# Two raw buffers for w2, w1 split in halves, and up and down products interleaved by halves in an expert stage

## The diff under test

The raw w2 gets two buffers, and the loads of w1 and w2 of expert e are issued one after the other. The split of w1 is done in two halves, each after the Gelu of half an up product. The split of w2 moves from the beginning of a step to its end, behind the second output half. TensorE goes half an up product, the transposes, the down product of 128 rows, the other half, the other 128 rows. The first w2 is split on VectorE before the first rows are taken.

```diff
-        wraw2 = big[:, W1:WB]
+        wraw2 = big[:, 0:2 * W2].rearrange("p (e w) -> p e w", e=2)
...
+            def load_expert(e):
+                if e >= 2:
+                    sp.wait_ge(w1_lo, NP1 * (e - 1))
+                if e:
+                    sp.wait_ge(w1_loaded, 16 * e)
+                sp.dma_start(wraw1[:, e % 2, :], wexp[e, :, 0:W1]).then_inc(w1_loaded, 16)
+                if e >= 2:
+                    sp.wait_ge(w2_lo, e - 1)
+                if e:
+                    sp.wait_ge(w2_loaded, 16 * e)
+                sp.dma_start(wraw2[:, e % 2, :], wexp[e, :, W1:WB]).then_inc(w2_loaded, 16)
...
 # ScalarE
             def pair(s, u, i, has):
                 if has(1):
                     to_split = act.value_load(table(t_split, s + 1), min_val=0, max_val=E * E - 1)
+                for h in range(2):
+                    if has(1):
+                        with if_used(act, s + 1):
+                            gelu(s + 1, (u + 1) % 4, (2 * h, 2 * h + 1))
+                        with act.If(to_split % E > 0):
+                            split_w1(to_split % E, h)
+                    scale_low(s, u, h)
+                if has(1):
                     with act.If(to_split >= E):
                         e = to_split // E
                         split_w2(e, e % 2)
-                    with if_used(act, s + 1):
-                        gelu(s + 1, (u + 1) % 4)
-                    with act.If(to_split % E > 0):
-                        split_w1(to_split % E)
-                for h in range(2):
-                    scale_low(s, u, h)
...
 # VectorE
-            split_w1(0)
+            for h in range(2):
+                split_w1(0, h)
+            split_w2(0, 0)
...
             def pair(s, u, i, has):
                 if has(1):
                     to_split = dve.value_load(table(t_split, s + 1), min_val=0, max_val=E * E - 1)
-                    with dve.If(to_split >= E):
-                        e = to_split // E
-                        split_w2(e, e % 2)
-                    with if_used(dve, s + 1):
-                        low_part(s + 1, (u + 1) % 4)
-                    with dve.If(to_split % E > 0):
-                        split_w1(to_split % E)
-                if has(2):
-                    with if_used(dve, s + 2):
-                        take_rows(s + 2, (u + 2) % 4, has(4))
                 for h in range(2):
+                    if has(1):
+                        with if_used(dve, s + 1):
+                            low_part(s + 1, (u + 1) % 4, (2 * h, 2 * h + 1))
+                        with dve.If(to_split % E > 0):
+                            split_w1(to_split % E, h)
+                    if h == 0 and has(2):
+                        with if_used(dve, s + 2):
+                            take_rows(s + 2, (u + 2) % 4, has(4))
                     dve.wait_ge(low_made, 2 * s + h + 1)
...
+                if has(1):
+                    with dve.If(to_split >= E):
+                        e = to_split // E
+                        split_w2(e, e % 2)
...
 # TensorE
-            up(0, 0, 0)
+            up(0, 0, 0, 0)
             row_transposes(1, 1)
+            up(0, 0, 0, 1)
...
-                if has(1):
-                    with if_used(pe, s + 1):
-                        up(s + 1, (u + 1) % 4, e1)
-                if has(2):
-                    with if_used(pe, s + 2):
-                        row_transposes(s + 2, (u + 2) % 4)
-                down(s, u, e0)
+                for h in range(2):
+                    if has(1):
+                        with if_used(pe, s + 1):
+                            up(s + 1, (u + 1) % 4, e1, h)
+                            if h == 0 and has(2):
+                                with if_used(pe, s + 2):
+                                    row_transposes(s + 2, (u + 2) % 4)
+                    down(s, u, e0, h)
```

More of the change, by code:

```diff
@@ L329, in _ @@
             sp.wait_ge(pv_psum, TILES)
[L330 to L339, removed]
-                if e:
[L341 to L347, removed]
+            def load_expert(e):
+                if e >= 2:
+                    sp.wait_ge(w1_lo, NP1 * (e - 1))
+                if e:
+                    sp.wait_ge(w1_loaded, 16 * e)
[5 more added lines that the diff above has]
+                sp.dma_start(wraw2[:, e % 2, :], wexp[e, :, W1:WB]).then_inc(w2_loaded, 16)
+            load_expert(0)
+            sp.wait_ge(wts_made, 1)
+            sp.dma_start(rows[0:TOK, D:D + 2].rearrange("(t p) c -> p t c", p=P), wts[:, :, :],
+                         allow_slow_non_contiguous=True).then_inc(wts_stored, 16)
+            load_expert(1)
+            for u in range(2):
+                sp.wait_ge(xg_loaded[u], 32)
+            for e in range(2, E):
+                load_expert(e)
         @block.gpsimd
@@ L605, in _, with raw, split_w1 @@
             act.activation(r_e2[:, :], r_s[:, :], ACT.Exp).then_inc(r_exp, 1)
-            def split_w1(e):
+            def raw(w, e, cols):
+                return w[:, e % 2, cols] if isinstance(e, int) else w[:, bass.ds(e % 2, 1), cols].squeeze(1)
+            def split_w1(e, h):
                 act.wait_ge(w1_loaded, 16 * e + 16)
-                for cols in PARTS1:
-                    src = wraw1[:, e % 2, cols] if isinstance(e, int) else wraw1[:, bass.ds(e % 2, 1), cols].squeeze(1)
-                    act.activation(ws1[:, 0, cols], src, ACT.Copy).then_inc(w1_hi, 1)
+                for cols in PARTS1[2 * h:2 * h + 2]:
+                    act.activation(ws1[:, 0, cols], raw(wraw1, e, cols), ACT.Copy).then_inc(w1_hi, 1)
             def split_w2(e, par):
@@ L617, in split_w2, with gelu @@
                 dst = ws2[:, par, 0, :] if isinstance(par, int) else ws2[:, bass.ds(par, 1), 0, :].squeeze(1)
-                act.activation(dst, wraw2, ACT.Copy).then_inc(w2_hi, 1)
-            split_w1(0)
-            def gelu(s, u):
+                act.activation(dst, raw(wraw2, e, slice(0, W2)), ACT.Copy).then_inc(w2_hi, 1)
+            for h in range(2):
+                split_w1(0, h)
+            def gelu(s, u, banks):
                 if not isinstance(s, int) or s >= 2:
                     act.wait_ge(down_psum, 2 * (s - 1))
-                for b in range(4):
+                for b in banks:
                     act.wait_ge(up_psum, 4 * s + b + 1)
@@ L648, in _ @@
             to_split = act.value_load(table(t_split, 0), min_val=0, max_val=E * E - 1)
-            gelu(0, 0)
-            with act.If(to_split > 0):
-                split_w1(to_split % E)
+            for h in range(2):
+                gelu(0, 0, (2 * h, 2 * h + 1))
+                with act.If(to_split > 0):
+                    split_w1(to_split % E, h)
             def pair(s, u, i, has):
@@ L940, in _, with raw, split_w1 @@
             dve.tensor_copy(t_used[:, :], r_p[0:1, 1, 3 + E:4 + E]).then_inc(pairs_made, 1)
-            def split_w1(e):
-                for n, cols in enumerate(PARTS1):
+            def raw(w, e, cols):
+                return w[:, e % 2, cols] if isinstance(e, int) else w[:, bass.ds(e % 2, 1), cols].squeeze(1)
+            def split_w1(e, h):
+                for n in range(2 * h, 2 * h + 2):
+                    cols = PARTS1[n]
                     dve.wait_ge(w1_hi, NP1 * e + n + 1)
-                    src = wraw1[:, e % 2, cols] if isinstance(e, int) else wraw1[:, bass.ds(e % 2, 1), cols].squeeze(1)
-                    dve.tensor_tensor(ws1[:, 1, cols], src, ws1[:, 0, cols].bitcast(fp32),
+                    dve.tensor_tensor(ws1[:, 1, cols], raw(wraw1, e, cols), ws1[:, 0, cols].bitcast(fp32),
                                       ALU.subtract).then_inc(w1_lo, 1)
@@ L954, in split_w2 @@
                           for k in range(2))
-                dve.tensor_tensor(lo, wraw2, hi.bitcast(fp32), ALU.subtract).then_inc(w2_lo, 1)
+                dve.tensor_tensor(lo, raw(wraw2, e, slice(0, W2)), hi.bitcast(fp32), ALU.subtract).then_inc(w2_lo, 1)
             dve.wait_ge(codes_psum, 1)
@@ L993, in take_rows, with low_part @@
                 dve.tensor_tensor(wrow[:, u, :, 3], wrow[:, u, :, 0], wrow[:, u, :, 1], ALU.add).then_inc(wrow_made, 1)
-            def low_part(s, u):
-                for b in range(4):
+            def low_part(s, u, banks):
+                for b in banks:
                     js = slice(2 * b, 2 * b + 2)
@@ L1004, in _ @@
             to_split = dve.value_load(table(t_split, 0), min_val=0, max_val=E * E - 1)
[L1005 to L1009, removed]
+            for h in range(2):
+                low_part(0, 0, (2 * h, 2 * h + 1))
+                with dve.If(to_split > 0):
+                    split_w1(to_split % E, h)
+                if h == 0:
+                    take_rows(1, 1, True)
             def pair(s, u, i, has):
@@ L1244, in _, with up @@
             PARTS = ((0, 0), (1, 0), (0, 1))
-            def up(s, u, e):
-                pe.wait_ge(xgT_made, s + 1)
-                for j in range(HJ):
+            def up(s, u, e, h):
```

(20 more changed lines are left out.)

## What the kernel has to compute

```python
x = x + _L0_xattn_ref(_layernorm(x), ctx_1024, ctx_1024, Wq, bq, Wk, bk, Wv, bv, Wo, bo)
...
# _L0_ffn_ref on _layernorm(x): 2048 tokens, D = 256, H = 1024, E = 8, K = 2
logits = jnp.einsum('bsd,ed->bse', x, router_w)
probs = jax.nn.softmax(logits, axis=-1)
topk_vals, topk_idx = jax.lax.top_k(probs, K)
...
for eid in range(e):
    w = jnp.sum(jnp.where(idx == eid, vals, 0), axis=-1)
    h = jax.nn.gelu(x_flat @ w1[eid].T, approximate=False)
    y = h @ w2[eid].T
    out = out + w[:, None] * y
```

## Where the time went without the edit

| what | value |
|---|---|
| time, median of 3 (range) | 493.56 us (491.65 to 496.0) |
| profiled execution: its time / its span | 496.27 us / 493.9 us |
| TensorE / VectorE / ScalarE / GpSimd busy, whole span | 87% / 67% / 52% / 52% |
| 240 to 250 us: TensorE busy, granted clock | 7.08 of 10 us, 0.84 |
| 250 to 260 us: TensorE busy, granted clock | 9.59 of 10 us, 0.68 |
| 260 to 270 us: TensorE busy, granted clock | 4.94 of 10 us, 1.00 |
| 300 to 320 us: TensorE, VectorE, ScalarE busy | 20.00, 12.07, 10.37 of 20 us |
| 380 to 400 us: TensorE, VectorE, ScalarE busy | 19.72, 17.44, 15.67 of 20 us |
| 460 to 480 us: TensorE busy | 16.44 of 20 us |
| 480 to 494 us: TensorE busy | 0.00 of 14 us |

### Profiler output for the unedited kernel

The page is one execution under the profiler, slowest core; times in us unless marked ns, Lnnn a source line. Parts: engine busy times, 40 slices in busy tenths (PEclk is TensorE's granted clock), DMA queues, the critical chain, the costliest instruction groups (busy, mean ns, idle before and its releaser), DMA issues.

```text
span 493.9 us, 11097 instructions
## 1 busy us (share of the span) xinstructions
PE 428.5 (87%) x3421; PEld 378.9 (77%) x3422; DVE 328.7 (67%) x701; ACT 258.3 (52%) x509; POOL 256.0 (52%) x302
## 2 busy tenths in 40 slices
PE   6678999999999999506775999999999999999950
PEld 3467988888888887302674999999999999999940
DVE  0668999999999998489175564654447875854310
ACT  1555776667676666240225554654447775744410
POOL 2569778787777887401310444535444545553231
PEclk7789999999999999955879999999999999999995
DMA  7310111121111111270226363263322675232121
GB/s 233 109 65 35 65 55 65 54 85 53 53 64 53 64 56 53 52 248 6 61 66 251 90 185 65 52 215 47 52 43 43 211 214 128 43 53 44 23 31 16
DMA packets 24483, 41.94 MB, mean 85 GB/s; under 512 B 5952, under 2 KB 19136, under 8 KB 22400
## 3 DMA queue, kind: packets, MB, share of 16 engines
q1 hardware_dynamic: 13664, 28.68, 16.4%
q0 software_dynamic: 7296, 10.01, 12.2%
q10 hardware_dynamic: 3488, 2.83, 1.8%
HBM read 25.75 MB, written 9.45 MB: 71 GB/s over the span
## 4 chain that ended last, share of the span: by engine, by line
PE 75%; DVE 10%; DMA 5%; POOL 4%; issue 3%; ACT 1%; SPq 0%; DVEq 0%; POOLq 0%; ACTq 0%
PE ps_s L1255 21%; PE ps_t L1272 12%; PE ps_s L1101 10%; PE ps_t L1275 6%; PE ps_t L1116 6%; PE ps_a L1134 3%; PE ps_a L1057 3%; PE ps_c L1151 3%; DMA result<-big,rowtok 2%; PE ps_a L1129 2%; PE ps_c L1238 2%; PE ps_c L1163 1%; DMA mask_sb<-in_headmask 1%; DMA big<-in_wexp 1%; PE ps_c L1157 1%
## 5 line engine op out<-in xcount | busy, mean ns | idle before, releaser
L484 POOL DMA_INDIRECT result<-big,rowtok x38 | 63.8, 1678 | 126.5 <-DMA result<-big,rowtok 74.1
L1255 PE MATMUL ps_s<-xgT,KB 128*128 128x256 f32 x912 | 116.3, 289 | 10.5 <-DVE xgT L984 7.2
L1255 PEld LDWEIGHTS ps_s<-xgT,KB 128*128 128x128 f32 x912 | 113.6, 197 | 13.1 <-issue 7.3
L1101 PE MATMUL ps_s<-KB 128*128 (+1 forms) x384 | 71.7, 323 | 9.1 <-DVE VP L746 3.2
L1101 PEld LDWEIGHTS ps_s<-KB 128*128 128x128 f32 x384 | 56.7, 192 | 13.9 <-issue 7.1
L452 POOL DMA_INDIRECT big<-rows,gtok x38 | 42.0, 1104 | 44.1 <-DVE gtok L963 23.8
L560 ACT ACTIVATE VP<-ps_t 128x512 f32<-128x512 f32 x80 | 47.5, 599 | 21.5 <-PE ps_t L1116 19.7
L1272 PE MATMUL ps_t<-KB,HTb 128*128 x160 | 56.7, 395 | 0.0
L389 POOL TENSOR_TENSOR half<-big 128x256 f32<-128x256 f32 x64 | 47.4, 741 | 17.7 <-ACT big L552 17.4
L757 DVE TENSOR_REDUCE mx<-ps_s 128x4 f32<-128x616 f32 x64 | 50.4, 788 | 4.8 <-PE ps_s L1101 4.7
L639 ACT ACTIVATE big<-ps_t,wrow 128x256 f32<-128x256 f32 x38 | 18.0, 478 | 67.5 <-PE ps_t L1275 67.0
(11 more groups left out here) (159 smaller groups left out, 779.9 us busy)
## 6 DMA issues: line engine op xcount, KB each, us to landing
VP<-in_wexp SPq DMA_DIRECT2D x8, 1024.0 KB, 7.4
big<-in_wexp SPq DMA_DIRECT2D x8, 1024.0 KB, 5.3
VP<-VP SPq DMA_DIRECT2D x16, 384.0 KB, 2.6
result<-x SPq DMA_DIRECT2D x16, 128.0 KB, 1.7
rows<-xn SPq DMA_DIRECT2D x16, 128.0 KB, 2.3
XS<-in_x ACTq DMA_DIRECT2D x1, 1536.0 KB, 12.2
big<-rows,gtok POOLq DMA_INDIRECT x38
result<-big,rowtok POOLq DMA_INDIRECT x38
```

The source lines that it names most:

```text
L484: pool.indirect_dma_start(out, bass.IndirectOffsetOnAxis(rowtok[:, u, h:h + 1], 0), ys[:, 2 * (u % 2) + h, :], None, compute_op=ALU.add).t ...
L1101: last = mm(ps_s[q % 2][:, j, 0:2 * KEYS].rearrange("p (h k) -> p h k", h=2), a[:, u, g, :], rhs, start=k == 0, stop=k == 2)
L1255: last = mm(ps_s[j // 4][:, j // 2 % 2, (j % 2) * PAIR:(j % 2 + 1) * PAIR], w1[:, w, k, j * P:(j + 1) * P], xgT[:, u % 2, a, k, :], start= ...
```

## On the chip

New time over old: 1.021, so slower.

| what | before | after |
|---|---|---|
| time, median of 10 (range) | 494.75 us (491.65 to 496.98) | 505.47 us (500.21 to 507.61) |
| profiled execution: its time / its span | 496.27 / 493.9 us | 500.65 / 498.9 us |

After to before the ratio is 1.021, with a 95% interval of 1.0169 to 1.025: the change costs about 10.7 us. The profiled execution of after is one of its shortest, so its trace shows less of the loss than the median. The mean granted clock of TensorE differs between executions, and goes with their times: the shortest (500.21 us) had 0.941 of full speed, the longest (507.61 us) 0.930.

What follows compares the result with a forecast made beforehand. TensorE was taken to bound the steady expert stage. Terms -8.5 - 1.8 + 12 gave +1.7 us, taken as +1 with the clock rising earlier at the start: 494.5 us, range 487 to 502.

Steps and rivals of the forecast that it cites:

- The wait at a renewal: Before the down product with a new w2: TensorE stands about 1.7 us at each of seven renewals, 12 us in all.
- the hand-overs: Passing work between engines from down product to split w2: included with scaling and both split parts in about 5 us.
- TensorE's work in that time: While w2 is split: only half an up product and the transposes, 2.81 + 0.44 = 3.25 us.
- The step that failed: At the start: the gate's clock rises earlier, taking the sum from +1.7 us to +1.
- 8.5 us at the start: Between up products of pairs 0 and 2: w2 loaded ahead and w1 renewed in halves give back 8 to 9 us.
- 1.8 us at the end: Second-last pair's first half finishes about 2.8 us earlier; the scatters behind it move from 473.93 to about 472 us.
- The slower way that the prediction named: Branches ahead of the two splits lengthen each wait to 2.5 us, giving 501 us; slower by over 1% had chance 0.27.

## Looking back

### Why the prediction was wrong

The main cause of the loss: the change moves the split of w2 to the end of a step and at the same time halves the TensorE work that stands between that point and the split's user. TensorE therefore waits for VectorE at each of the seven renewals (the places where a new expert's w2 is split), 15.0 us in all, and after some of these waits runs the next matmuls at half clock, about 10 us more in the median. With only the split put back to the beginning of the step the kernel took 480.18 us instead of 505.47.

- Forecast: 494.5 us, no change that matters, 487 to 502. Measured: 505.47 us, 2.1% slower. The waits were foreseen, with the right mechanism; the loss of clock behind them was not.
- The wait at a renewal was put at about 1.7 us, 12 us in all. It was 2.1 us on average, 15.0 us in all. The instructions were read rightly (0.48 us for scaling an output half, 1.92 us for ScalarE's part of the split and 2.29 us for VectorE's); the hand-overs were put at 0.3 us and took 0.9: at one renewal 0.15 us around the scaling on ScalarE, 0.38 us from ScalarE to VectorE and 0.39 us from VectorE to TensorE, 5.61 us from the end of the down product to the next. Working from the durations of instructions alone made the chain 0.6 us too short; TensorE's work in that time was put at 3.25 us and took 3.43, which gave 0.2 us back.
- The step that failed is the clock. The prediction let the clock rise earlier at the start, a gain of 0.7 us, and had no term for its fall behind the new waits. TensorE stood for about 2.2 us between dense stretches, and after three of the seven waits of the profiled execution a step of two matmuls took 0.64 us instead of 0.35, which is 1.2 GHz instead of 2.4 (granted clock 0.51 behind one of them); each such fall lost about 1.6 us, since a half down product took 4.60 us instead of 3.05. With eight matmuls put into each wait the granted clock stayed at 1.00 from 265 to 300 and from 400 to 450 us, where it had been 0.94 and 0.97, and the kernel took 495.66 us: 9.8 us of the median hung on the clock. At 1.6 us each that would be about six falls in a median execution, an estimate; the profiled execution, 4.8 us shorter than the median, had three. The Trainium skill, "TensorE: Matmul & The Clock Gate", section "HAM oscillation — how this bites in real kernels", tells of a wait that comes back with every tile and lets the array start the next one at the low clock, so that the price is paid per tile; this trace agrees in kind, with three of seven. The waits in that section's example are of about 3 to 5 us; here waits of 2.2 us sufficed.
- The gains were put at 8.5 us at the start and 1.8 us at the end. With only the split put back they can be seen undisturbed: 9.9 us from the first up product to that of pair 2, the third group of 256 rows (21.24 us instead of 31.12), and at the end 5.4 us instead of 6.8 between TensorE's last matmul (end 461.95, before 476.44) and the start of the last scatter (467.31, before 483.24), 1.4 us. Together with some 2.7 us of the stretch between, where the kernel before still did its third up product at a lower clock (7.22 us), that makes 14.0 us, close to the 14.2 us by which this version's median beats the kernel before; the two profiled executions differ by 16.0 us of span, and the other 2.0 lie ahead of the first up product (237.27 us instead of 239.22), where their cause was not looked for. So the gains, too, were larger than forecast: 14.2 us against 8.5 + 1.8 + 0.7 = 11.0.
- The sum by the measured terms: -14.2 for the gains, +15.5 for the waits (495.66, with the waits filled, less 480.18, with the split early), +9.8 for the clock, +11.1 us against 494.38. It comes out at 505.47 by construction, as each term is the difference of two measured times. What bears on it independently is read from the change's own trace: 15.0 us of waits, and three falls at 1.55 us, which with 495.66 us make 500.3 where that execution took 500.65.
- That the interleaving costs TensorE nothing was rightly left out of the sum: with the up and down products still interleaved by halves and the split early, TensorE was busy for 150 of 150 us from 300 us on. Nor does the late split cost anything where TensorE goes by whole products: with two raw buffers and the late split alone the kernel took 484.78 us and no down product waited for w2. Only the two together wait, since the split's 5.6 us fit into the time of a whole up product's 5.6 us and the transposes, with some 0.3 us to spare, and do not fit into that of half a product, 2.8 us, and the transposes.
- The slower way that the prediction named, branches in front of the splits that lengthen each wait to 2.5 us, gave 501 us. The waits stayed below that (2.3 us at most), and the time still passed 501 us: the missing term was the clock. Cutting the late split into two pieces, so that VectorE begins while ScalarE still works, brought the waits down to 9.3 us (1.4 us at most) and the time to 491.59 us.

### What to carry to other kernels

Interleaving an engine's work more finely halves the time that it gives to whatever is made between two pieces; before moving a producer in the same change, add up its chain from the last thing it waits for to its user, hand-overs included, and compare it with the piece that is left. Price a new wait on TensorE with what it does to the clock behind it, not by its length alone: here 15.0 us of waits cost 25 us (505.47 us, against 480.18 with the split early). Where such a wait can't be avoided, shortening it (two pieces pipelined over ScalarE and VectorE: 13.9 us back) pays more than its own length.

### What had not been expected of the hardware

Waits of 2.2 us between stretches in which TensorE was busy all the time were followed by half clock after some of them and not after others: in one execution at 262.46, 289.55 and 443.35 us, but not at 328.56 us after a wait of 2.19 us too. The change's executions spread over 7.4 us (500.21 to 507.61 us at mean clocks of 0.941 and 0.930), in line with a number of falls that differs between them; those of the kernel before spread over 5.3 us, so not all of it need come from there. With waits of at most 1.4 us (the split in two pieces) the profiled execution had no such fall from 265 to 450 us, and the times lay within 3.3 us. What decides between the waits of equal length was not tried.
